# Attention phases in two halves of the queries, and a mask of scores read as bytes

**Profiler page.** One profiled execution on the slowest core, in us unless ns is written; L12 is line 12 of the kernel. 1 busy time (PEld: TensorE's weight loads), 2 busy tenths in 40 slices (PEclk: granted clock), 3 DMA queues, 4 the chain that ended last, 5 costly groups with the idle time before them and its releaser, 6 DMA issues.

```text
span 895.0 us, 15038 instructions
## 1 busy us (share of the span) xinstructions
PE 850.3 (95%) x5320; PEld 430.6 (48%) x5320; DVE 734.4 (82%) x1776; ACT 599.3 (67%) x970; POOL 744.1 (83%) x269
## 2 busy tenths in 40 slices
PE   6789999999999999999999999999999999999884
PEld 2344454454554545455545545545454555555332
DVE  2888788789888988889788898789888897898686
ACT  4666767658776577857776587765778577753551
POOL 2247799997999889997999979998899979999503
PEclk9899999999999999999999999999999999999998
DMA  4210012100230004100141002200041001200021
GB/s 158 83 36 26 12 29 89 48 25 25 71 101 29 13 25 141 48 25 1 27 140 48 25 24 73 98 32 13 25 142 48 26 1 48 71 1 1 1 95 48
DMA packets 39833, 44.09 MB, mean 49 GB/s; under 512 B 1744, under 2 KB 35664, under 8 KB 39760
## 3 DMA queue, kind: packets, MB, share of 16 engines
q1 hardware_dynamic: 39760, 43.13, 15.0%
HBM read 34.73 MB, written 8.39 MB: 48 GB/s over the span
## 4 chain that ended last, share of the span: by engine, by line
PE 78%; DVE 13%; ACT 4%; POOL 3%; issue 1%; DMA 1%; SPq 0%; ACTq 0%; DVEq 0%; POOLq 0%
PE ot_ps L318 21%; PE ps L302 16%; PE ps L341 11%; PE ps L328 9%; PE ps L350 6%; PE ps L371 6%; DVE ps L468 5%; PE ps L306 5%; DVE ps L447 4%; PE ps L360 3%; ACT probs L621 3%; POOL psums L809 3%; DVE psums L456 1%; DMA adj_u<-in_adj_dram 1%; PE ps L334 1%
## 5 line engine op out<-in xcount | busy, mean ns | idle before, releaser
L468 DVE CUSTOM_DVE_ANT_0 ps<-ps,mask_n 128x512 f32<-128x512 f32 x512 | 342.7, 715 | 117.4 <-PE ps L328 117.4
L809 POOL TENSOR_TENSOR psums<-psums,probs 128x2048 f32<-128x2048 f32 x90 | 411.2, 4569 | 21.3 <-ACT probs L621 11.6
L621 ACT ACTIVATE probs<-ps 128x512 f32<-128x512 f32 x512 | 279.2, 595 | 127.7 <-DVE ps L447 123.7
L447 DVE TENSOR_TENSOR ps<-ps,mask_t 128x512 f32<-128x512 f32 x512 | 322.8, 699 | 12.5 <-PE ps L306 12.5
L318 PE MATMUL ot_ps<-probs,v_sb 128*64 128x512 f32 x1024 | 248.5, 606 | 0.0
L302 PE MATMUL ps<-staged 64*128 64x512 f32 x1536 | 227.0, 399 | 9.8 <-ACT probs L621 8.3
L302 PEld LDWEIGHTS ps<-staged 64*128 64x128 f32 x1536 | 146.7, 186 | 49.1 <-ACT probs L621 17.1
L328 PE MATMUL ps<-staged 64*128 64x512 f32 x512 | 121.7, 470 | 7.6 <-ACT probs L621 3.2
L809 POOL TENSOR_TENSOR psums<-probs 128x2048 f32<-128x2048 f32 x15 | 68.6, 4576 | 58.4 <-ACT probs L621 58.4
L318 PEld LDWEIGHTS ot_ps<-probs,v_sb 128*64 128x64 f32 x1024 | 62.4, 136 | 108.3 <-issue 105.2
L328 PEld LDWEIGHTS ps<-staged 64*128 64x128 f32 x512 | 51.8, 184 | 115.3 <-issue 68.2
(11 more groups left out here) (66 smaller groups left out, 633.0 us busy)
## 6 DMA issues: line engine op xcount, KB each, us to landing
xt_sb<-in_xt_dram SPq DMA_DIRECT2D x16, 512.0 KB, 4.0
adj_u<-in_adj_dram SPq DMA_DIRECT2D x32, 256.0 KB, 2.8
adj_u<-in_adjt_dram SPq DMA_DIRECT2D x32, 256.0 KB, 2.6
y<-in_x_dram SPq DMA_DIRECT2D x8, 1024.0 KB, 5.5
out_dram<-y SPq DMA_DIRECT2D x16, 512.0 KB, 3.0
wq<-in_wq_dram SPq DMA_DIRECT2D x1, 256.0 KB, 2.7
wk<-in_wk_dram SPq DMA_DIRECT2D x1, 256.0 KB, 5.1
wv<-in_wv_dram SPq DMA_DIRECT2D x1, 256.0 KB, 3.0
```

Source lines behind the costliest of these rows:

```text
L447: nc.vector.tensor_tensor(out=banks[h][:], in0=banks[h][:], in1=mask_t[:, j, f * HALF:(f + 1) * HALF], op=ALU.add).then_inc(S["masked"], 1)
L468: nc.vector.tensor_tensor_reduce(out=banks[h][:], in0=banks[h][:], in1=mask_n[:, i, f * HALF:(f + 1) * HALF], scale=1.0, scalar=-3.0e38, o ...
L621: nc.scalar.activation(probs[j % RING][:, h, f * HALF:(f + 1) * HALF], banks[h][:], ACT.Exp, scale=SCALE).then_inc(S["p_ready"], 1)
L809: nc.gpsimd.tensor_tensor(out=psums[:], in0=(probs[0] if j == 1 else psums)[:], in1=probs[j % RING][:], op=ALU.add).then_inc(S["sum_done"], 1)
```

**Starting point.**

| | value |
|---|---|
| time, median of 3 runs | 898.6 us (896.68 to 898.98) |
| profiled execution, its own time | 896.73 us |
| its span in the profile | 895.0 us |
| mean granted TensorE clock | 0.984 |
| TensorE (PE) busy | 850.3 us (95%) |
| GpSimd (POOL) busy | 744.1 us (83%) |
| VectorE (DVE) busy | 734.4 us (82%) |
| ScalarE (ACT) busy | 599.3 us (67%) |

**Task.**

```python
x, adj: (8, 1024, 256) f32 and (8, 1024, 1024) bool; HEADS = 4, DIM_HEAD = 64
q, k, v = split_heads(x @ Wq), split_heads(x @ Wk), split_heads(x @ Wv)
sim = jnp.einsum('bhid,bhjd->bhij', q, k) * 64 ** (-0.5)
sim = jnp.where(adj[:, None, :, :], sim, -jnp.finfo(sim.dtype).max)
attn = jax.nn.softmax(sim, axis=-1)
out = jnp.einsum('bhij,bhjd->bhid', attn, v)          # then the heads are merged
x = _layernorm(x + out @ Wo + bo, axis=-1)            # no gain, no offset, eps 1e-5
```

**Change tried.** A phase now runs in two halves of the queries. Block n of a phase is two tiles of keys with one half of 512 queries, so that blocks 0 to 3 finish the first half and blocks 4 to 7 the second. The row maxima of the second half of a phase are found in the phase's own first half, and those of the next phase's first half in its second half. Row sums, normalisation, low parts, bias and layer norm are done by halves. The output of the first half of a batch's queries is computed in the phase that finishes it or soon after. The transposed mask stays in memory as the bytes 0 and 1 that the transfer brought: VectorE adds the byte and -1 to scores that are held divided by 2^80, and the exponential's scale restores them. The sets of high and low parts go from four to three. After the last block the sums, the normalisation and the output are done for the second half alone, part of it in quarters.

```diff
-BIG = 2.0 ** 100
+
+BIG = 2.0 ** 80
...
 def phase_order(pp):
...
-    begin = {0: [("v", 2)], 1: [("o", 3)]}[pp]
+    begin = {0: {0: [("o", 1)], 4: [("o", 2)]}, 1: {0: [("prj", (3, 1))], 4: [("prj", (3, 2))]}}[pp]
     extra = {
-        0: {1: [("v", 3)], 2: [("prj", 0)], 3: [("prj", 1)], 4: [("prj", 2)], 5: [("prj", 3)], 6: [("o", 0), ("o", 1)], 7: [("o", 2)]},
-        1: {1: [("prj", 0), ("agg", 0)], 2: [("prj", 1)], 3: [("v", 0), ("scale", 0)], 4: [("prj", 2), ("scale", 2)],
-            5: [("v", 1), ("scale", 4)], 6: [("scale", 6)], 7: [("prj", 3)]},
+        0: {1: [("v", 2)], 2: [("v", 3)], 3: [("prj", (0, 2))], 5: [("o", 3)], 6: [("prj", (1, 2))], 7: [("prj", (2, 2)), ("agg", 1)]},
+        1: {1: [("prj", (0, 2)), ("scale", 4)], 2: [("prj", (1, 2)), ("scale", 6)], 3: [("prj", (2, 2))], 5: [("v", 0)], 6: [("v", 1)],
+            7: [("o", 0)]},
     }[pp]
-    after = {0: {7: [0, 1]}, 1: {0: [2, 3]}}[pp]
-    order = [("mt", 0)] + begin
-    for j in range(8):
-        order += [("max", (j, 0)), ("s", (j, 0)), ("s", (j, 1)), ("max", (j, 1))]
-        order += [("st", c) for c in after.get(j, [])]
-        order += [("att", j - 1)] if j else [("att_before", 7), ("raw", 0), ("l", 0), ("l", 1)]
-        order += extra.get(j, [])
-        if j in (1, 2, 4, 6):
-            order.append(("conv", j // 2))
+    after = {0: {1: [("st", 0)], 2: [("st", 1), ("agg", 0)], 5: [("st", 2), ("scale", 0)], 6: [("st", 3), ("scale", 2)]}, 1: {}}[pp]
+    order = []
+    for n in range(8):
+        if n % 4 == 0:
+            order += [("mt", n // 4)] + begin[n]
+        order += [("max", (n, 0)), ("s", (n, 0)), ("s", (n, 1)), ("max", (n, 1))] + after.get(n, [])
+        order += [("att", n - 1)] if n else [("att_before", 7)]
+        if n % 4 == 0:
+            order.append(("raw", 0 if n else 1))
+        if n % 4 == 1:
+            order.append(("l", 0 if n > 4 else 1))
+        order += extra.get(n, [])
+        order += [("conv", c) for c in CONV_AT[pp].get(n, [])]
     return order
 
 
...
+CONV_AT = [{7: [0]}, {1: [1], 3: [2], 5: [3]}]
...
 ORDERS = [phase_order(0), phase_order(1)]
...
-PROLOGUE = [("conv", (0, False), 1), ("prj", 0, 0), ("prj", 1, 0), ("conv", (1, False), 1), ("prj", 2, 0), ("prj", 3, 0)]
-for _i, _more in enumerate([[("prj", 0, 1)], [("prj", 1, 1), ("conv", (2, False), 1)], [("prj", 2, 1)],
-                            [("prj", 3, 1), ("conv", (3, False), 1)], [("v", 0, 1), ("conv", (0, True), 1)], [("v", 1, 1)],
-                            [("conv", (1, True), 1)], [("conv", (2, True), 1)]]):
-    PROLOGUE += [("max", (_i, 0), 1), ("max", (_i, 1), 1)] + _more
+PROLOGUE = [("prj", (0, 1)), ("prj", (1, 1)), ("conv", 0), ("prj", (2, 1)), ("prj", (3, 1)), ("conv", 1)]
+for _n, _more in zip(range(4, 8), [[("prj", (0, 2)), ("prj", (1, 2))], [("conv", 2), ("prj", (2, 2)), ("prj", (3, 2))],
+                                   [("v", 0), ("conv", 3)], [("v", 1)]]):
+    PROLOGUE += [("max", (_n, 0))] + _more[:len(_more) // 2] + [("max", (_n, 1))] + _more[len(_more) // 2:]
...
+LOW_AFTER = [{(0, 2): 3, (1, 2): 6, (2, 2): 7}, {(3, 1): 0, (0, 2): 1, (1, 2): 2, (2, 2): 3, (3, 2): 4}]
...
+        def max_of(s, n):
+
+            return s + n // 4, (n + 4) % T
+
+        def block_before(s, n):
+
+            return (s, n - RING) if n >= RING else (s - 1, n - RING + T)
...
+            def load_mask(b, c):
+
+                if b > 0:
+                    sp.wait_ge(S["masked"], n_unit(b * 2 - 1, 4 + c, 1, 1))
+                sp.dma_start(mask_t[:, 2 * c:2 * c + 2], adjt_v[b, c]).then_inc(mask_in[c], 16)
...
-            def scores(s, r, j, f, banks):
...
+            def scores(s, n, a, banks):
...
+                r, j, f = s % 3, 2 * (n % 4) + a, n // 4
+                if n == 0 and a == 0:
+                    pe.wait_ge(S["lo_done"], n_prj(s, 3))
...
+                if n % 4 == 0 and a == 0:
+                    pe.wait_ge(S["mrow_done"], n_half(s, f))
                 for h in range(2):
                     own = slice(h * DH, (h + 1) * DH)
-                    nc.tensor.matmul(banks[h][:], sel[own], mrow[own, fs], start=False, stop=True).then_inc(S["st_full"], 1)
...
+            def rows(s, f, bank):
+                pe.wait_ge(S["m_done"], n_half(s, f) * 2)
...
-            attend(2 * B - 1, 1, T - 1)
-            for f in range(2):
-                row_sums(2 * B - 1, f, take("l", f, B, 0)[0], 1)
-            for c in range(4):
+
+
+            end = 2 * B - 1
+            bank, = take("o", 1, B, 0)
+            output(1, bank)
+            banks = [take("l", 1, B, 0)[0], take("l", 1, B, 0)[0]]
+            attend_tile(end, T - 1, 0)
+            pe.wait_ge(S["sum_done"], n_sum(end, T - 2))
+            for c in range(2):
+                qs = slice(c * HALF // 2, (c + 1) * HALF // 2)
+                for h in range(2):
...
+                last.then_inc(S["l_full"], 1)
+            attend_tile(end, T - 1, 1).then_inc(S["pv_done"], 1)
+            for c in range(2, 4):
                 bank, = take("o", c, B, 0)
-                pe.wait_ge(S["n_done"], 2 * B - 1 + c // 2)
-                pe.wait_ge(S["half_done"], 2)
+                pe.wait_ge(S["half_done"], 2 * (c - 1))
                 output(c, bank)
...
-            def mask(s, j, f, banks):
+            def mask(s, n, a, banks):
+                j, f = 2 * (n % 4) + a, n // 4
+                if s % 2 == 0 and f == 0 and a == 0:
+                    dve.wait_ge(mask_in[n], 16 * (s // 2 + 1))
                 for h in range(2):
-                    dve.wait_ge(S["st_full"], n_unit(s, j, f, h))
-                    nc.vector.tensor_tensor(out=banks[h][:], in0=banks[h][:], in1=mask_t[:, j, f * HALF:(f + 1) * HALF],
-                                            op=ALU.add).then_inc(S["masked"], 1)
...
+                    dve.wait_ge(S["st_full"], n_unit(s, n, a, h))
+                    nc.vector.scalar_tensor_tensor(out=banks[h][:], in0=mask_t[:, j, f * HALF:(f + 1) * HALF], scalar=-1.0, in1=banks[h][:],
+                                                   op0=ALU.add, op1=ALU.add).then_inc(S["masked"], 1)
...
+                        nc.vector.tensor_reduce(m[:, at:at + T], mx[:, 4 * f:4 * f + 4], AX_X, ALU.max).then_inc(S["m_done"], 1)
+
+            def rows(s, f, bank):
+
+                dve.wait_ge(S["mt_full"], n_half(s, f))
+                rows = slice(0, DH + T)
+                nc.vector.tensor_tensor(out=mrow[rows].rearrange("p (t q) -> p t q", q=P),
+                                        in0=bank[rows, 0:P].rearrange("p (a q) -> p a q", a=1).to_broadcast([DH + T, T // 2, P]),
+                                        in1=place[rows].to_broadcast([DH + T, T // 2, P]),
+                                        op=ALU.mult).then_inc(S["mrow_done"], 1)
...
-            dve.wait_ge(S["l_full"], n_half(2 * B - 1, 0))
-            dve.wait_ge(S["n_done"], 2 * B - 1)
-            nc.vector.reciprocal(rsum[:, fs], bank[:]).then_inc(S["half_done"], 1)
-            dve.wait_ge(S["half_done"], 1)
-            dve.wait_ge(S["ot_raw"], n_half(2 * B - 1, 0))
-            nc.vector.tensor_tensor(out=ot[:, 1, fs], in0=ot[:, 1, fs], in1=rsum[:, fs], op=ALU.mult).then_inc(S["half_done"], 1)
...
+            quarters = [slice(HALF, HALF + HALF // 2), slice(HALF + HALF // 2, N)]
+            dve.wait_ge(S["l_full"], n_half(2 * B - 1, 1))
+            nc.vector.reciprocal(rsum[:, quarters[0]], sum_banks[0][:, 0:HALF // 2]).then_inc(S["half_done"], 1)
+            dve.wait_ge(S["half_done"], 1)
+            dve.wait_ge(S["pv_done"], n_tile(2 * B - 1, T - 1))
+            dve.wait_ge(S["o_full"], n_four(B - 2, 3))
+            nc.vector.tensor_tensor(out=ot[:, 1, quarters[0]], in0=ot_ps[:, 1, 0:HALF // 2], in1=rsum[:, quarters[0]],
+                                    op=ALU.mult).then_inc(S["half_done"], 1)
+            dve.wait_ge(S["newton"], (4 * B - 1) * 3 + 3)
+            nc.vector.tensor_tensor(out=ot[:, 1, quarters[1]], in0=ot_ps[:, 1, HALF // 2:HALF], in1=rsum[:, quarters[1]],
+                                    op=ALU.mult).then_inc(S["half_done"], 2)
...
-                dst = (mask_t if transposed else mask_n)[:, 2 * c:2 * c + 2, :]
-                nc.scalar.activation(dst, adj_u8[n % 3][:], ACT.Copy, bias=-BIG, scale=BIG).then_inc(S["conv"], 1)
...
+                    act.wait_ge(S["max_red"], n_max(b * 2 - 1, 2 * c + 1, 1, 1))
+                nc.scalar.activation(mask_n[:, 2 * c:2 * c + 2, :], adj_u8[n % 3][:], ACT.Copy, bias=-1.0, scale=1.0).then_inc(S["conv"], 1)
+
+            def exp(s, n, a, banks):
+                if a == 0 and s * T + n >= RING:
+                    before = block_before(s, n)
+                    act.wait_ge(S["pv_done"], n_tile(*before))
+                    act.wait_ge(S["sum_done"], n_sum(*before))
                 for h in range(2):
-                    act.wait_ge(S["masked"], n_unit(s, j, f, h))
-                    nc.scalar.activation(probs[j % RING][:, h, f * HALF:(f + 1) * HALF], banks[h][:],
```

(221 more changed lines are left out.)

339 lines of the change are left out of this document (137 added, 202 removed).

**After the run.** The edit cost 6.6% of the run time.

The changed kernel takes 957.25 us (median of 4 runs, 956.41 to 957.58) against 898.0 us for the kernel before in the same comparison: a ratio of 1.066, 95% interval 1.064 to 1.068. It was predicted at 895 us in a range of 880 to 909, so it went the other way and came out far outside. The profiled execution spans 955.9 us, 60.9 more than before, at a mean granted TensorE clock of 0.968 (0.984 before).

A forecast was written before the change was run, and what follows sets the result against it. TensorE was taken to bound the steady part, with GpSimd's row-sum loop the main cost: 898.6 - 18 (ends) + 4 (transpositions) + 12 (waits), about 896; predicted 895 us, range 880 to 909.

The forecast's parts named there:

- ScalarE and VectorE are not the limit: Steady part: TensorE sets the pace, busy 109.52 of 110 us, so dropping the transposed mask's conversion buys nothing by itself.
- the deviation: Layer norm's small deviation operations on GpSimd, between two row sums of a batch's second phase: about 1.9 us.
- GpSimd's loop: Second phase, between two row sums: about 29.4 us of GpSimd's loop against TensorE's 26.1, so TensorE waits up to 3 us.
- 12 counted as likeliest: TensorE's waits at row sums, up to 3 us in each of seven batches: 12 of these 21 us likeliest.
- 24 as the worst: Row-sum waits paid in full and the other halves waiting too: 3.5 us per batch, 24 in all.
- One more transposition: Steady part, TensorE: one added small transposition of the maxima per phase, perhaps 0.25 us, or 4 us in 16 phases.
- The ends: Prologue and last 35 us together: about 18 us gained, after the last phase takes back about 4.
- in front: Prologue: half of the first phase's row maxima leave, about 11 us, of which TensorE's own prologue work leaves about 10.
- the tail: Last 35 us: late reciprocal halved, two of four output blocks leave with residuals and statistics, together about 12 us.
- the bytes bring nothing by themselves: Steady part: dropping ScalarE's conversion of the transposed mask buys nothing by itself.
- the worst case of the one mechanism that was known: Row-sum waits for GpSimd paid in full, other halves waiting too: 908 us; slower was given 0.34.

**Why the prediction was wrong.**

**The main cause, which the prediction did not have.** The new list puts the scaling of the earlier batch's second half (`scale 4`) into block 1 of a batch's second phase on ScalarE. It needs GpSimd's deviation, and GpSimd does that behind a normalisation which waits for ScalarE's own reciprocal. So ScalarE idles 6.0 us in six batches and 7.1 in the last, the exponentials of block 2 come late, and TensorE waits 6.3 us for a bank (7.1 in the last batch). With GpSimd's deviation moved ahead of that normalisation and nothing else changed, the kernel went from 957.3 to 923.0 us and the batch from 115.9 to 110.6 in the mean: 34 us of the 59 lost. With the scaling moved two blocks later instead, it took 929.0. The Trainium skill says that ScalarE's, VectorE's and GpSimd's queues are strict FIFO ("PSUM — Partial Sum Buffer", Engine vs sequencer instructions); this trace agrees for ScalarE, as exponentials whose scores VectorE had masked by 555.82 us start only at 561.64, behind a scaling that waited until 558.84.

**The step that failed** is the one that took ScalarE to cost nothing because it is not the fullest engine. The prediction said that ScalarE and VectorE are not the limit, gave ScalarE's new list no term in its sum, and entered the deviation only as 1.9 us of GpSimd's time. That size was right (2.0 us, from 556.85 to 558.81). What was not asked is who waits for the deviation and what stands behind that waiter in its list. ScalarE, busy 69 of 116 us a batch, held up the fullest engine for 6.3 us or more in each batch but the first.

**GpSimd's loop was right in size and wrong in weight.** The prediction's main cost was that each half's row sums wait for GpSimd's additions, in a loop put at 29.4 us between two row sums of the second phase, against 26.1 us of TensorE's work. In the changed kernel the loop, from the row sums at 548.71 us to the end of the last of the six additions at 578.1, takes 29.4 us. There it is hidden: TensorE comes to the next row sums only at 584.11, since it has lost 6.3 us and more on the way, and taking 4 us of bias per batch from GpSimd gave 4.6 us in all and nothing in the batches' steps. With the first wait gone the loop shows: the row sums wait 2.2 us a batch in the mean, and 20.0 us in the whole execution, against 12 counted as likeliest and 24 as the worst. With GpSimd lightened on top, by leaving out most of the bias and of the refinement of the reciprocal, the batch went from 110.6 to 107.4 and the kernel from 923.0 to 893.2 us. So the waits that the prediction counted are there, but they are the second limit, and taking GpSimd's work away brought 30 us, more than their own time.

**The new order itself was undersized.** One more transposition was put at 0.25 us a phase, 0.5 a batch; it takes 0.42 us a phase (1.71 us of transpositions a batch, against 0.88 before). With both waits out of the way the batch is still 2.85 us longer than the 104.5 before: TensorE is busy 1.0 us more, most of it these transpositions, and idles 1.8 more, in short waits of up to 0.8 us for banks that ScalarE empties. Which part of the change brings these short waits was not tested.

**The ends** were right in front and too good behind. The first scores start at 32.56 us and not at 43.75, a gain of 11.2 where 10 was forecast; but only 2.1 of it is left at the row sums of the second batch's second phase (201.68 us against 203.76). From the last exponential to the end it is 21.6 us and not 26.9: 5.3 gained, where about 12 was forecast for the tail.

**That the bytes bring nothing by themselves** was right: alone in the kernel before they took 898.7 us against 898.3 (ratio 0.997 to 1.001), though they take 50 us of work from ScalarE.

**The range** failed with the term for ScalarE's wait, which it did not have. Its upper bound was the worst case of the one mechanism that was known, and the second mechanism lay on top.

**What to carry to other kernels.**

When a change reorders the fixed lists of in-order engines, follow each moved piece to the result that it waits for and ask when that result is produced in the new order; a piece of 1 us that waits holds up everything behind it, whatever the share of its engine says. Price a new dependence between two engines as a loop, from a result back to itself, and compare the loop with the bottleneck's work between the same two points. When a fix brings half of what the theory says, look at the list of waits for the one that has come up in its place: here the second limit was in the trace all the time, covered by the first.

**What was not expected of the hardware.**

A wait of 6.3 us on TensorE cost more than 6.3 us here. After the one at 562.27 us the granted clock was 0.50 (1.2 GHz), and the first projection took 3.68 us in place of 1.89; with GpSimd's deviation moved ahead, and so the wait taken away, a batch had 105.6 us of TensorE's busy time in place of 107.4. Waits of about 2 us at the row sums brought the clock down in some batches only. In the kernel with the deviation moved ahead, a wait of 2.00 us left the next projection of the values at 1.92 us, and that batch had a mean granted clock of 1.00 and took 110.02 us. In the next batch a wait of 1.98 us was followed by a clock of 0.50, the projection took 3.31 us, and the batch had 0.98 and took 111.61. The length of the wait alone does not tell them apart: one of 2.29 us left the clock at 1.00.
